# Splitting the last attention sum and its weight products into two column parts

### Which function is being tuned?

```python
h0 = jnp.maximum(_layernorm(x), 0.0)
# with x := h0, adj_a = adj_b = adj
type_sum = adj @ x
attn_a = sigmoid(concat([type_sum, x], 1) @ Wa.T + ba)
attn_b = sigmoid(concat([type_sum, x], 1) @ Wb.T + bb)
h = x @ W_sa
scores = (h @ a_sa[0, :256])[:, None] + (h @ a_sa[0, 256:])[None, :]
e = where(adj != 0, exp(-leaky_relu(scores, 0.01)), 0.0)
x_a = (e / (sum(e, axis=1, keepdims=True) + 1e-05)) @ h
x_b = adj @ (x @ W_gcnb) + b_gcnb
out = x_input + sigmoid(attn_a * x_a + attn_b * x_b)
```

### What does the change do?

The last pair of column blocks is taken out of the common loop. For it TensorE first makes all six products of half f = 0 of both blocks and then all six of half f = 1. The products with the weights of the last group follow in the same halves: the f = 0 products of all four row blocks, then the denominators, then the f = 1 products. Each row block has a bank of its own (the two of `post_ps` and the two of `conv_ps`), and the denominators go to a bank of `e_ps`. VectorE's shares of the last group wait for the denominators alone and read them there.

```diff
--- before.py
+++ after.py
@@ -239,6 +239,10 @@
 
         def own_dots(g):
             return g * (3 * GB)
+
+
+        def last_ps(ib):
+            return (post_ps if ib < 2 else conv_ps)[:, ib % 2, 0:D]
 
         def tile_wait(eng, t):
             slot, use, _ = SLOT[t]
@@ -650,11 +654,16 @@
 
             def shares(g):
                 rows = slice(g * GB, (g + 1) * GB)
-                dve.wait_ge(post_mm, GB * RUN_AT["attn", g] + 1)
+                if g < NG - 1:
+                    dve.wait_ge(post_mm, GB * RUN_AT["attn", g] + 1)
+                    den = post_ps[:, 0, D:D + 3 * GB]
+                else:
+                    dve.wait_ge(den_mm, NG)
+                    den = e_ps[:, 0, 0:3 * GB]
                 dve.wait_ge(ceps_done, g + 1)
-                dve.tensor_tensor(dn[:, :], post_ps[:, 0, D:D + 2 * GB:2], ceps[:, rows], ALU.add).then_inc(dn_step, 1)
+                dve.tensor_tensor(dn[:, :], den[:, 0:2 * GB:2], ceps[:, rows], ALU.add).then_inc(dn_step, 1)
                 dve.wait_ge(dn_step, 3 * g + 1)
-                rdn = post_ps[:, 0, D + 2 * GB:D + 3 * GB]
+                rdn = den[:, 2 * GB:3 * GB]
                 dve.reciprocal(rdn, dn[:, :]).then_inc(dn_step, 1)
                 dve.wait_ge(dn_step, 3 * g + 2)
                 dve.wait_ge(gate_done, g + 1)
@@ -665,7 +674,8 @@
                 dve.wait_ge(v_done, GB * g + ib + 1)
                 if ib == 0:
                     dve.wait_ge(dn_step, 3 * g + 3)
-                dve.scalar_tensor_tensor(out=stage[:, g % 2, ib, :], in0=post_ps[:, ib % 2, 0:D], scalar=ca[:, ib:ib + 1],
+                ps = post_ps[:, ib % 2, 0:D] if g < NG - 1 else last_ps(ib)
+                dve.scalar_tensor_tensor(out=stage[:, g % 2, ib, :], in0=ps, scalar=ca[:, ib:ib + 1],
                                          in1=stage[:, g % 2, ib, :], op0=ALU.mult, op1=ALU.add).then_inc(y_done, 1)
 
             def own_bias(g):
@@ -786,12 +796,45 @@
                         mm.then_inc(attn0_done, 1)
                 mm.then_inc(attn_done, 1)
 
-            def times_w(out_cols, ib, cols):
+            def last_attn():
+
+                p = NPAIR - 1
+                pe.wait_ge(glo_done, p + 1)
+                for f in range(2):
+                    cols = slice(f * P, (f + 1) * P)
+                    for h in range(2):
+                        j, hi, lo = NB - 2 + h, g_hi[:, p % RH, h, :], g_lo[:, p % RH, h, :]
+                        pe.matmul(attn_ps[:, f, :], x_hi[:, j, cols], hi, start=False, stop=False)
+                        pe.matmul(attn_ps[:, f, :], x_lo[:, j, cols], hi, start=False, stop=False)
+                        mm = pe.matmul(attn_ps[:, f, :], x_hi[:, j, cols], lo, start=False, stop=(h == 1))
+                        if f == 1:
+                            mm.then_inc(attn_done, 1)
+                        elif h == 1:
+                            mm.then_inc(attn0_done, 1)
+
+            def times_w(out_cols, ib, cols, fs=(0, 1)):
                 rows = slice(ib * P, (ib + 1) * P)
-                parts = [(a, w, f) for f in range(2) for a, w in ((s_hi, w_hi), (s_hi, w_lo), (s_lo, w_hi))]
-                for i, (a, w, f) in enumerate(parts):
-                    mm = pe.matmul(out_cols, a[:, f, rows], w[:, f, cols], start=(i == 0), stop=(i == len(parts) - 1))
-                mm.then_inc(post_mm, 1)
+                for f in fs:
+                    pe.matmul(out_cols, s_hi[:, f, rows], w_hi[:, f, cols], start=(f == 0), stop=False)
+                    pe.matmul(out_cols, s_hi[:, f, rows], w_lo[:, f, cols], start=False, stop=False)
+                    mm = pe.matmul(out_cols, s_lo[:, f, rows], w_hi[:, f, cols], start=False, stop=(f == 1))
+                if fs[-1] == 1:
+                    mm.then_inc(post_mm, 1)
+
+            def last_rows_out():
+
+                k = RUN_AT["attn", NG - 1]
+                pe.wait_ge(z_out, 2 * GB * NG)
+                pe.wait_ge(slo_done, 2 * k + 1)
+                for ib in range(GB):
+                    times_w(last_ps(ib), ib, slice(0, D), (0,))
+                pe.wait_ge(merge_done, NG)
+                for b in range(GB):
+                    mm = pe.matmul(e_ps[:, 0, 2 * b:2 * b + 2], etot[:, b * P:(b + 1) * P], ones[:, :], start=True, stop=True)
+                mm.then_inc(den_mm, 1)
+                pe.wait_ge(slo_done, 2 * k + 2)
+                for ib in range(GB):
+                    times_w(last_ps(ib), ib, slice(0, D), (1,))
 
             def rows_out(kind, g, ib):
                 k = RUN_AT[kind, g]
@@ -829,6 +872,9 @@
             for c in BEFORE:
                 conv(c)
             for p in range(NPAIR):
+                if p == NPAIR - 1:
+                    last_attn()
+                    continue
                 attn(2 * p)
                 attn(2 * p + 1)
                 for c in AFTER[p]:
@@ -837,8 +883,7 @@
                     for ib in range(GB):
                         if p == at + ib:
                             rows_out(kind, g, ib)
-            for ib in range(GB):
-                rows_out("attn", NG - 1, ib)
+            last_rows_out()
 
 
 def kernel(x, adj, L0_gnn_W_sa, L0_gnn_a_sa, L0_gnn_W_gcnb, L0_gnn_b_gcnb, L0_gnn_Wa, L0_gnn_ba, L0_gnn_Wb, L0_gnn_bb):
```

### What did one profiled run look like?

One profiled execution on the slowest core, in us unless ns is written; L12 is line 12 of the kernel. 1 busy time (PEld: TensorE's weight loads), 2 busy tenths in 40 slices (PEclk: granted clock), 3 DMA queues, 4 the chain that ended last, 5 costly groups with the idle time before them and its releaser, 6 DMA issues.

```text
span 673.8 us, 8971 instructions
## 1 busy us (share of the span) xinstructions
PE 641.4 (95%) x2967; PEld 434.5 (64%) x3016; DVE 517.7 (77%) x926; ACT 397.5 (59%) x603; POOL 378.7 (56%) x204
## 2 busy tenths in 40 slices
PE   4599899999999999999999999999999999999996
PEld 2144576666676676666667677667666676667785
DVE  3976799767787687758877699796965787666694
ACT  5576667564664745547555576564764665654662
POOL 4556455645475446644466456865576447544493
PEclk9799999999999999999999999999999999999999
DMA  8698976776677756966687555974688666776340
GB/s 330 216 329 304 357 255 174 256 227 211 196 253 267 234 191 221 326 191 216 192 281 271 180 174 179 344 251 162 210 275 275 205 203 221 263 234 206 102 148 32
DMA packets 45982, 154.35 MB, mean 229 GB/s; under 512 B 6256, under 2 KB 6896, under 8 KB 45936
## 3 DMA queue, kind: packets, MB, share of 16 engines
q1 hardware_dynamic: 22464, 79.70, 35.8%
q10 hardware_dynamic: 23472, 74.09, 32.7%
HBM read 149.56 MB, written 4.21 MB: 228 GB/s over the span
## 4 chain that ended last, share of the span: by engine, by line
PE 87%; DVE 4%; DMA 4%; issue 2%; ACT 1%; POOL 1%; DVEq 0%; ACTq 0%
PE attn_ps L782 16%; PE attn_ps L783 16%; PE attn_ps L784 16%; PE conv_ps L766 15%; PE conv_ps L765 13%; PE post_ps L793 7%; DMA raw<-in_adjt 2%; PE attn_ps L765 1%; DVE junk L580 1%; DMA xin<-in_x 1%; PE attn_ps L766 1%; DVE g_all L613 1%; PE post_ps L819 1%; DMA wst<-in_wsat 1%; DVE s_lo L628 0%
## 5 line engine op out<-in xcount | busy, mean ns | idle before, releaser
L360 POOL TENSOR_TENSOR esum<-esum,g_all 128x1024 f32<-128x1024 f32 x120 | 294.9, 2457 | 241.6 <-DVE g_lo L620 240.4
L620 DVE TENSOR_TENSOR g_lo<-g_all,g_hi 128x1024 fp32r<-128x1024 f32 x128 | 199.6, 1560 | 78.1 <-ACT g_hi L443 77.7
L443 ACT ACTIVATE g_hi<-g_all 128x1024 fp32r<-128x1024 f32 x128 | 135.1, 1056 | 176.4 <-PE attn_ps L784 162.2
L782 PE MATMUL attn_ps<-g_hi,x_hi 128*128 128x512 f32 x512 | 210.6, 411 | 1.5 <-DVE s_lo L628 1.5
L783 PE MATMUL attn_ps<-g_hi,x_lo 128*128 128x512 f32 x512 | 200.2, 391 | 0.0
L784 PE MATMUL attn_ps<-g_lo,x_hi 128*128 128x512 f32 x512 | 199.9, 390 | 0.0
L613 DVE SCALAR_TENSOR_TENSOR g_all<-e_ps,cap,raw 128x512 f32<-128x512 f32 x256 | 178.9, 739 | 18.2 <-ACT e_ps L436 12.3
L436 ACT ACTIVATE e_ps<-lbc,nr 128x512 f32<-128x512 f32 x256 | 166.1, 678 | 29.6 <-DVE g_all L613 20.1
L766 PE MATMUL conv_ps<-raw,xl 128*128 128x512 bf16 x448 | 173.3, 387 | 3.5
L765 PE MATMUL conv_ps<-raw,xh 128*128 128x512 bf16 x403 | 156.7, 389 | 2.2 <-DMA raw<-in_adjt 2.1
L782 PEld LDWEIGHTS attn_ps<-g_hi,x_hi 128*128 128x128 f32 x512 | 96.1, 188 | 25.2 <-issue 1.9
(11 more groups left out here) (66 smaller groups left out, 462.6 us busy)
## 6 DMA issues: line engine op xcount, KB each, us to landing
raw<-in_adjt SPq DMA_DIRECT2D x128, 512.0 KB, 4.5
raw<-in_adjt ACTq DMA_DIRECT2D x128, 512.0 KB, 3.8
xres<-in_x SPq DMA_DIRECT2D x8, 512.0 KB, 6.8
xin<-in_x ACTq DMA_DIRECT2D x14, 256.0 KB, 6.3
xg<-in_x SPq DMA_DIRECT2D x7, 512.0 KB, 7.3
out<-xres SPq DMA_DIRECT2D x7, 512.0 KB, 3.9
lbc<-l_scratch ACTq DMA_DIRECT2D x8, 256.0 KB, 5.6
wraw<-in_weights ACTq DMA_DIRECT2D x1, 514.0 KB, 6.8
```

Of the source, the lines that this page charges most:

```text
L360: pool.tensor_tensor(s, s, src, ALU.add).then_inc(esum_done, 1)
L443: act.activation(g_hi[:, p % RH, :, :], g_all[:, p % RG, :, :], ACT.Copy).then_inc(ghi_done, 1)
L620: dve.tensor_tensor(g_lo[:, p % RH, :, :], g_all[:, p % RG, :, :], g_hi[:, p % RH, :, :].bitcast(F32), ALU.subtract).then_inc(glo_done, 1)
L782: pe.matmul(attn_ps[:, f, :], x_hi[:, j, cols], hi, start=(j == 0), stop=False)
```

### How fast was the old version?

| what | value |
|---|---|
| time, median of 3 runs | 676.23 us (674.61 to 678.39) |
| the profiled execution's own time | 675.8 us |
| its span in the profile | 673.8 us |
| TensorE (PE) busy | 641.4 us, 95% |
| VectorE (DVE) busy | 517.7 us, 77% |
| ScalarE (ACT) busy | 397.5 us, 59% |
| GpSimd (POOL) busy | 378.7 us, 56% |
| granted TensorE clock, mean | 0.995 of full speed |

### Did it help?

The edit saved 0.51% of the run time.

| what | before | after |
|---|---|---|
| median time | 675.79 us (674.61 to 678.39) | 673.93 us (672.73 to 675.38) |
| ratio of the times | | 0.9949, 95% interval 0.9925 to 0.9974 |
| the profiled execution's own time | 675.8 us | 673.97 us |
| its span | 673.8 us | 672.2 us |
| end of the last attention product | 662.96 us | 663.04 us |

The account below looks back on a forecast made before the run. TensorE was taken to bound the kernel, with a serial tail setting the end. TensorE's 2.2 us gain, partly given back by VectorE, left 1.6 us: 676.2 - 1.6 = 674.6 us, between 672.9 and 676.3.

Parts of the forecast that it names:

- The first half is split early and its products overlap the second split: In the tail, first half split by about 663.0 instead of 663.65, products overlapping the second split; TensorE gains about 2.2 us.
- VectorE gives part of it back: Behind TensorE's products, small steps hold the first mix until 666.3; finishing sums end at 669.5, leaving about 1.6 us gained.
- The step that failed: In the tail, two batches of 12 products taken at 1.54 and 1.70 us; no term for TensorE's clock.
- The way feared: In the tail, four open sums make 24 products cost 0.28 us each, a loss of 2.2 us; chance 0.03 of slower.

### Why was the prediction half right: the order was sized, the clock was not?

The main cause of the gain is the order that was forecast: from the last attention product to the last finishing sum the kernel took 8.13 us before and 6.39 us after, 1.74 us less, against 1.6 us forecast. Over repeated executions the change saved more: the ratio of 0.9949 (0.9925 to 0.9974) is 3.4 us, 1.8 to 5.1 (the medians were 1.9 us apart); in a second comparison it was 0.9963 (0.9945 to 0.9981), 2.5 us, 1.3 to 3.7 (medians 2.35 us apart). The median of 673.9 us lies within the forecast of 672.9 to 676.3 us; 676.2 us times the first ratio is 672.8, just outside. The forecast had the right sign, and the right mechanism for 1.7 us of it. What it lacked is TensorE's clock.

- **The first half is split early and its products overlap the second split: right.** The forecast let the 12 products of the first half run from 663.0 to 664.5, the denominators to 665.5 and the rest to 667.0. In the trace they started at 663.24, the denominators' last result was there at 665.7, and the rest ended at 667.2.
- **VectorE gives part of it back: right.** The forecast put the first mix at 666.3 and the end of the last finishing sum at 669.5; the trace has 666.44 and 669.43.
- **What earns these 1.7 us: mostly the halves.** With the halves alone, in the two old banks, the tail (from the last attention product to the last finishing sum) was 6.78 us, 1.35 us less than before; with a bank for each row block alone it was 7.30 us (TensorE kept busy, so at full clock), 0.83 us less. The two do not add up to the 1.74 us of both together, because with both VectorE's shares, mixes and finishing sums run on without a gap and set the end. Both kernels also had the change's third part, denominators in a bank of their own and shares that wait for these alone; what that earns by itself was not tried, and an earlier first mix would also free the old bank earlier.
- **The step that failed: the wait was priced as idle time only, and a slow clock behind it at nothing.** The sum took every product of the tail at the pace of the one profile at hand, 12 in 1.54 us. That was an execution in which the granted clock stayed at 1.00. In a second profile of the same kernel the clock was at half from about 664.0 to 667.4, the two batches took 2.33 and 2.35 us instead of 1.54 and 1.70, and the tail 9.03 us instead of 8.13. So the wait of TensorE that the change cuts (1.46 us before, 0.21 us after) can be followed by a slow stretch that cost 0.9 us there.
- **The cause, as filling the wait shows it.** With eight products that nobody reads put into TensorE's waits of the old kernel, and nothing else changed, the time fell by a ratio of 0.9971 (0.9956 to 0.9987), 2.0 us, while the tail of its profile stayed at 8.15 us. With own banks alone the tail was 8.82 us at half clock and the ratio 0.9995 (0.9977 to 1.0013); with the same wait filled it was 7.30 us at full clock and 0.9977 (0.9959 to 0.9995), intervals that overlap. The mean granted clock of all timed executions agrees: 0.9888 to 0.9900 in the kernels with the unfilled wait, and 0.9918 to 0.9926 beside them with the wait filled or cut (0.9907 in the change's first six executions, beside which none is on record for the old kernel). The old kernel lies 0.0018 to 0.0033 below those that it was compared with; times 674 us, and doubled for a clock at half, that is a rough estimate of 2.4 to 4.5 us more at half clock in an execution, wherever it lies: about one stretch of the 3.4 us seen in the tail.
- **What the two parts come to.** 1.7 us are from the order, seen in the profiles. A clock that no longer falls while the last products run adds about 0.9 us in an execution that would have had the slow stretch, so 2.6 us at most by these two profiles. That covers the 2.5 us of the second comparison. It lies in the interval of the first (1.8 to 5.1 us) but below its 3.4 us, and what makes up the rest is not shown.
- **The way feared did not come.** Four open sums in four banks were to make products cost 0.28 us each; they started 0.12 us apart.

The Trainium skill (page "TensorE: Matmul & The Clock Gate", section "What's actually happening") says that the throttled clock is the default and that activity releases it. The trace agrees: the engine stood idle for 1.46 us, and in two of the three profiles with that wait unfilled its products then ran at the lower level, 1.2 GHz, for 3.4 us; in the five profiles with the wait filled or cut to 0.21 us none did. The page's table in "Why this matters for your kernels" advises against longer waits than this one; by these runs a wait of 1.46 us followed by 1.0 us of small products can already do it.

What stays open is the size of the second part. How often the clock falls in the tail itself was not counted, the intervals are as wide as that part, and the 2.0 us of the filled wait are more than the 0.9 us that a slow stretch was seen to cost in that kernel. The stages ahead of the tail scatter by more than the whole gain: the end of the last attention product lay between 661.07 and 664.72 us in the eight profiles, earliest in a run of the old kernel, and nothing shows that the change moves it. That the old kernel against itself gave 1.0000 (0.9979 to 1.0022) shows that the comparison does not favour either side.

### What carries over to other kernels?

A wait of TensorE can cost more than its length, because its clock can be lower behind it; where a tail has a wait like the 1.46 us here, look at the granted clock of that stretch in more than one profile, and at the mean clock of the timed executions, before sizing a change. Filling the wait with products that nobody reads is a short test of how much of a gain is the clock. Starting the next stage on the half that is ready removes the wait for real, and here did so without the further banks for the row blocks.

### What did the runs show of the hardware?

The same program shows the clock fall in its tail in one execution and not in the next: 1.00 throughout in the first profile of the old kernel, 0.51 from 664.0 to 667.4 in the second. The fall came 1.2 us (own banks alone) and 1.4 us (second profile of the old kernel) after TensorE had taken up work again, not during its wait: in the latter it waited until 662.53, and the first products behind still started 0.12 us apart. A stretch at half clock lasted 3.4 us and cost 0.9 us where TensorE would partly have waited for a bank anyway (9.03 against 8.13 us), and 1.5 us where its products ran through (8.82 against 7.30 us). A fall behind the last product cost nothing: in the profile after, the clock averaged 0.71 from 667.3 to the end, when only VectorE, ScalarE and the stores were left, and the tail took 6.39 us; in the second profile of the changed kernel it was 1.00 there and the tail took 6.42 us:

```profile
667.30:672.20 4.90, 0.00 (x0) 0.00 (x0) 2.13 (x7) 1.25 (x4) 0.00 (x0) 0.71 0.32 107
```

```profile
667.10:672.00 4.90, 0.00 (x0) 0.00 (x0) 2.14 (x7) 1.26 (x4) 0.00 (x0) 1.00 0.32 107
```

The clock also falls ahead of the tail, in both orders. Between 18 and 34 us it averaged 0.68 or 0.79 in each of the eight profiles; between 70 and 84 us it averaged 0.76 or 0.88 in five and 1.00 in three, two of them of the old kernel. From the profile after, the two stretches:

```profile
18.00:34.00 16.00, 8.62 (x27) 3.00 (x27) 15.97 (x67) 10.17 (x23) 9.61 (x12) 0.68 0.58 196
70.00:84.00 14.00, 11.43 (x47) 6.19 (x46) 12.48 (x15) 10.11 (x15) 7.75 (x4) 0.88 1.01 389
```
